# Routing rebuilt around half-precision token codes, and the neighbour product moved to the last stretch

## What was changed

- `before`, `ones`, `onehot` and the table operands become float16. A tagged copy of the one-hot (partition number and tile number, made by GpSimd) is gone: the table row itself carries the token's number as the bits of a float32, shifted so that its float16 form is exact, and is multiplied in by the comparison (`is_equal`, then `mult`). The table has 64 rows in place of 128, and the slot's token is read back by a shift and a subtraction.
- The count of earlier pairs, which GpSimd added up in `seen`, is formed by TensorE: eleven products in place of two, one of them adding the carried counts, which ScalarE copies out as `counted`.
- The layer norm's small steps are split: VectorE adds EPS and forms the shift, GpSimd raises to the power, ScalarE normalises three tiles and GpSimd the fourth.
- The order of the work in a step changes on all four engines.
- The neighbour product and its maximum move to the last stretch, which loads the normalised rows once more (512 KB a group).

```diff
@@ ACT, first stretch
                     if c:
+                        act.activation(counted[:], psP[0:1, G * E:(G + 1) * E], ACT.Copy).then_inc(count_copied[q], 1)
                         act.activation(prefix[q][:], psP[:, 0:G * E], ACT.Copy).then_inc(prefix_copied[q], 1)
                     if a:
                         ...
                             act.activation(xT[q][:, ch, :], psT[ch][:], ACT.Copy).then_inc(xT_done[q], 1)
+                    if z:
+                        act.wait_ge(norm_step[q], 3 * (i + 1))
+                        ...
+                        for t in range(LN_ACT):
+                            act.activation(xn[q][:, t, :], x_in[q][:, t, :], ACT.Identity, ...)
+                    if a:
+                        act.wait_ge(gate_done[q], i + 1)
+                        act.activation(score[q], psL[:, 0:G * E]..., ACT.Sigmoid).then_inc(score_done[q], 1)
                     if c:
                         act.wait_ge(posdot_done[q], i + 1)
                         for k in range(K2):
                             act.activation(pos_junk[:, k], posdot[:, k, :], ACT.Copy, accum_out=rec[q][:, k:k + 1])
                         ...
-                    if z:
-                        act.wait_ge(norm_step[q], 4 * (i + 1))
-                        ...
-                        for t in range(G):
-                            act.activation(xn[q][:, t, :], x_in[q][:, t, :], ACT.Identity, ...)
-                    if a:
-                        act.wait_ge(gate_done[q], i + 1)
-                        act.activation(score[q], ..., ACT.Sigmoid).then_inc(score_done[q], 1)
@@ DVE, first stretch
                     if bb:
-                        for j in range(G // 2):
-                            dve.wait_ge(gnn_done[q], G // 2 * i + j + 1)
-                            dve.reduce_max(rec[q][:, K2 + 2 * j:K2 + 2 * j + 2], psA[j]..., AX.X)
                         ...
-                        for t in range(G):
-                            dve.max_index(idx8[q][:, t, :], top8[q][:, t, :], score[q][:, t, :])
+                        find((0, 1))
+                    if z:
+                        dve.wait_ge(mv_done[q], 2 * G * (i + 1))
+                        dve.tensor_scalar(var_eps[q][:], mv[q][:, :, 1], EPS, None, ALU.add)
+                    if bb:
+                        find((2, 3))
+                    if z:
+                        dve.wait_ge(norm_step[q], 3 * i + 2)
+                        dve.scalar_tensor_tensor(norm[q][:, 1, :], mv[q][:, :, 0], -1.0, norm[q][:, 0, :],
+                                                 ALU.mult, ALU.mult).then_inc(norm_step[q], 1)
                     if bb:
                         dve.tensor_tensor(onehot[q][:], ..., ALU.is_equal).then_inc(onehot_done[q], 1)
                     if c:
-                        place(range(1, K2))
+                        for k in range(K2):
+                            dve.wait_ge(pos_done[q], K2 * i + k + 1)
+                            tile = (2 * i + q) * G + k // TOPK
+                            dve.tensor_scalar(at_pos[q][:, k, :], slot_iota[:], rec[q][:, k:k + 1],
+                                              token_value[:, bass.ds(tile, 1)], ALU.is_equal, ALU.mult)
@@ PE, first stretch
                     if a:
                         (8 transposes, as before)
-                        neighbours(0)
+                    if bb:
+                        pe.wait_ge(onehot_done[q], i + 1)
+                        pe.matmul(psP[:, 0:(G + 1) * E]..., ones[0:1, :],
+                                  counted[:].unsqueeze(1).to_broadcast([1, G + 1, E]), start=True, stop=False)
+                        for k in range(TOPK):
+                            pe.matmul(psP[:, 0:G * E]..., before[:], oh[:, :, k, :], start=False, stop=False)
+                        for later in range(1, G + 1):
+                            for k in range(TOPK):
+                                last = pe.matmul(psP[:, later * E:(G + 1) * E]..., ones[:],
+                                                 oh[:, 0:G + 1 - later, k, :], start=False, ...)
+                        last.then_inc(prefix_done[q], 1)
+                    if a:
                         (8 gate products, as before)
-                        neighbours(1)
                     if c:
-                        tabulate(range(K2 // 2))
-                    if bb:
-                        pe.matmul(psP[:, 0:G * E], before[:], mask[q]..., start=True, stop=False)
-                        pe.matmul(psP[:, 0:G * E], ones[:], seen[q]..., start=False, stop=True)
-                    if c:
-                        tabulate(range(K2 // 2, K2)).then_inc(table_done[c[1]], 1)
+                        tabulate(range(K2)).then_inc(table_done[c[1]], 1)
@@ POOL, first stretch
                     if c:
                         (posdot, as before)
                     if z:
-                        pool.tensor_tensor(var_eps[q][:], mv[q][:, :, 1], eps[:], ALU.add)
-                        pool.tensor_tensor(neg_mean[q][:], mv[q][:, :, 0], minus_one[:], ALU.mult)
+                        pool.wait_ge(norm_step[q], 3 * i + 1)
                         pool.tensor_tensor(norm[q][:, 0, :], var_eps[q][:], minus_half[:], ALU.pow)
-                        pool.tensor_tensor(norm[q][:, 1, :], neg_mean[q][:], norm[q][:, 0, :], ALU.mult)
+                        pool.wait_ge(norm_step[q], 3 * (i + 1))
+                        for t in range(LN_ACT, G):
+                            pool.tensor_scalar(xn[q][:, t, :], x_in[q][:, t, :], norm[q][:, 0, t:t + 1],
+                                               norm[q][:, 1, t:t + 1], ALU.mult, ALU.add)
-                    if bb:
-                        (mask, four seen, two tagged)
@@ last stretch: SP, PE, DVE, ACT
+                def load_rows(i, q):
+                    wait_reuse(sp, gnn_done[q], i, G // 2)
+                    sp.dma_start(rows_c[q], xn_dram[bass.ds(row0, G * D)].rearrange("(t d) n -> d t n", t=G))
@@ PE, behind the shared expert's first products of group bb
+                        pe.wait_ge(rows_loaded[q], 16 * (i + 1))
+                        wait_before(pe, gmax_done, bb, G // 2)
+                        for j in range(G // 2):
+                            pe.matmul(psA[j][:], adjT[:], rows_c[q][:, 2 * j:2 * j + 2, :]..., start=True, stop=True)
@@ DVE, behind h_lo of group bb, and at the end of the step
+                        for j in range(G // 2):
+                            dve.wait_ge(gnn_done[q], G // 2 * i + j + 1)
+                            dve.reduce_max(gmax[q][:, 2 * j:2 * j + 2], psA[j]..., AX.X)
+                    if bb:
+                        dve.tensor_scalar(added[q][:], gmax[q][:], bias[:, 0:1], 0.0, ALU.add, ALU.max)
@@ ACT
+                        act.wait_ge(added_done[q], i + 1)
                         ...
                             act.activation(pair_rows[q][:, TOPK * t, :], pair_rows[q][:, TOPK * t, :],
-                                           ACT.Identity, bias=tok_now[q][:, 0, t:t + 1], scale=tok_now[q][:, 1, t:t + 1])
+                                           ACT.Identity, bias=added[q][:, t:t + 1], scale=tok_now[q][:, 0, t:t + 1])
```

More of the change, by code:

```diff
@@ L36 @@
 G = 4
-REC = 7 * G
+REC = 6 * G
+LN_ACT = 3
+VALUE_BASE = 113 << 10
+VALUE_SHIFT = 13
 def run_stages(engine, step, depth, pairs, peeled=1):
@@ L125, in build @@
         ident = sb("ident", [P, P], F32)
-        ones = sb("ones", [P, P], BF16)
-        before = sb("before", [P, P], BF16)
-        zero = sb("zero", [P, 512], BF16)
+        ones = sb("ones", [P, P], FP16)
+        before = sb("before", [P, P], FP16)
+        zero = sb("zero", [P, 512], FP16)
         slot_iota = sb("slot_iota", [P, CAP], FP16)
         expert_iota = sb("expert_iota", [P, E], F32)
-        part_iota = sb("part_iota", [P, 1], F32)
-        tile_iota = sb("tile_iota", [P, B], F32)
+        token_id = sb("token_id", [P, B], U32)
+        token_code = sb("token_code", [P, B], U32)
+        token_value = token_code[:].bitcast(F32)
+        join = sb("join", [E, E], FP16)
+        table = sb("table", [E, CAP], FP16)
+        token_bits = sb("token_bits", [P, S * E], U32)
+        counted = sb("counted", [1, E], FP16)
         minus_half = sb("minus_half", [P, G], F32)
-        minus_one = sb("minus_one", [P, G], F32)
-        eps = sb("eps", [P, G], F32)
-        join = sb("join", [P, E], BF16)
         adj_raw = sb("adj_raw", [P, P], F32)
@@ L176, in build @@
         idx8 = sb2("idx8", [P, G, 8], U32)
[L177 to L181, removed]
+        rec = sb2("rec", [P, K2], F32)
+        onehot = sb2("onehot", [P, G, TOPK, E], FP16)
         prefix = sb2("prefix", [P, G * E], F32)
@@ L184, in build @@
         posdot = sb("posdot", [P, K2, E], F32)
-        at_pos = [work_a[q][:, 0:2048].bitcast(BF16).rearrange("p (k s) -> p k s", k=K2) for q in range(2)]
+        at_pos = [work_a[q][:, 0:2048].bitcast(FP16).rearrange("p (k s) -> p k s", k=K2) for q in range(2)]
```

(147 more changed lines are left out.)

125 lines of the change are left out of this document (35 added, 90 removed).

## The computation

```python
def gnn(x, W1, W2, b):                       # W1 = W2 = adj, [128, 128]
    A = einsum('od,bdn->bon', W1, x)
    C = einsum('od,bdn->bon', W2, x) + b[None, :, None]
    return max(relu(A[:, :, None, :] + (C - A)[:, :, :, None]), axis=-1)

def ffn(x, gate_w, w1, w3, w2, sw1, sw3, sw2):   # E=64 experts, K=2, CAP=512 slots
    xf = x.reshape(-1, 256)                      # 16384 tokens
    scores = sigmoid(xf @ gate_w.T)
    top_scores, top_idx = top_k(scores, 2)
    top_scores = 2.5 * top_scores / (top_scores.sum(-1) + 1e-20)
    pos = (rank of each token-expert pair among the pairs of its expert)
    buf[expert, pos] = the token's row, dropped where pos >= CAP
    y = (silu(buf @ w1) * (buf @ w3)) @ w2
    routed = sum over the 2 experts of top_score * y[expert, pos]
    shared = silu(xf @ sw1) * (xf @ sw3) @ sw2
    return shared + routed

x = x + gnn(layernorm(x), adj, adj, b)           # x: [128, 128, 256]
x = x + ffn(layernorm(x), ...)
```

## The kernel as it stood

| what | value |
|---|---|
| median of three runs | 1014.78 us (1014.3 to 1016.94) |
| span of the profiled execution | 1011.1 us |
| busy over the span: PE, DVE, ACT, POOL | 869.5, 772.6, 608.4, 744.3 us |
| 0 to 270 us: PE, DVE, ACT, POOL busy | 228.73, 252.84, 197.64, 207.56 us |
| 270 to 640 us: PE, DVE, ACT, POOL busy | 343.48, 266.14, 240.04, 261.88 us |
| 640 to 1011 us: PE, DVE, ACT, POOL busy | 297.28, 253.63, 170.75, 274.81 us |
| 100 to 200 us: DVE busy | 100.00 us |
| neighbour maxima on DVE, one group | 2 reductions, 1.27 us together |
| position sums on ACT, one group | 8, one each 0.24 us |
| scores on ACT, one group | 0.36 us |
| gathers of the last stretch on POOL | 8 a group, 1.07 us each; one group every 11.0 us |

### Profiler output for the unedited kernel

How to read it: one execution, slowest core, us unless ns; L and a number is a source line. 1 busy time by engine, 2 the same in 40 slices (tenths; PEclk the granted TensorE clock), 3 DMA queues, 4 the chain that set the end, 5 groups by cost and what they waited for, 6 DMA issues and landing times.

```text
span 1011.1 us, 20062 instructions
## 1 busy us (share of the span) xinstructions
PE 869.5 (86%) x4809; PEld 700.2 (69%) x4809; DVE 772.6 (76%) x1837; ACT 608.4 (60%) x1734; POOL 744.3 (74%) x917
## 2 busy tenths in 40 slices
PE   6888888888579999989999999787887788878875
PEld 4555555555268888878888888676766677767764
DVE  5999999999747777767777767377677766776756
ACT  5877777877446666666666656254455445544533
POOL 4888878888577777677777674477777777777774
PEclk9999999999779999999999999999999999999888
DMA  6655566555258888888888877667787777777765
GB/s 198 233 189 187 200 206 216 187 187 202 64 152 268 270 272 266 259 256 265 272 269 268 262 243 234 234 195 243 226 236 240 229 220 242 240 242 238 236 199 164
DMA packets 139189, 227.71 MB, mean 225 GB/s; under 512 B 15584, under 2 KB 106144, under 8 KB 139168
## 3 DMA queue, kind: packets, MB, share of 16 engines
q1 hardware_dynamic: 114592, 160.33, 45.7%
q0 software_dynamic: 24576, 67.14, 25.0%
HBM read 143.52 MB, written 83.89 MB: 225 GB/s over the span
## 4 chain that ended last, share of the span: by engine, by line
POOL 29%; PE 22%; issue 17%; DMA 5%; DVE 2%; POOLq 0%; ACT 0%; DVEq 0%; SPq 0%; ACTq 0%
POOL work_a L539 24%; PE bank L267 16%; PE bank L978 5%; POOL xn L523 5%; DMA xn<-xn_rows,token_now 4%; DVE work_a L741 1%; DMA slot_rows<-x_in 1%; DMA xn<-xn_rows,token_of 1%; PE bank L940 0%; DVE rec L714 0%; DMA work_a<-slot_rows,slot_now 0%; DVE idx L734 0%; DVE work_a L853 0%; POOLq L67 0%; DVE top L721 0%
## 5 line engine op out<-in xcount | busy, mean ns | idle before, releaser
L539 POOL DMA_INDIRECT work_a<-slot_rows,slot_now x256 | 274.8, 1073 | 103.2 <-issue 82.2
L523 POOL DMA_INDIRECT xn<-xn_rows,token_now x248 | 253.0, 1020 | 84.8 <-issue 77.7
L267 PE MATMUL bank<-xT_hi,sw_hi 128*128 128x512 f32 x256 | 112.3, 439 | 66.9 <-DVE xT_lo L874 65.5
L674 ACT ACTIVATE work_a<-work_a,tok_now 128x256 f32<-128x256 f32 x128 | 66.6, 591 | 168.8 <-DMA work_a<-slot_rows,slot_now 168.8
L853 DVE SCALAR_TENSOR_TENSOR work_a<-work_a,tok_now 128x256 f32<-128x256 f32 x128 | 60.9, 488 | 103.0 <-ACT work_a L674 102.3
L267 PEld LDWEIGHTS bank<-xT_hi,sw_hi 128*128 128x128 f32 x256 | 52.8, 206 | 83.5 <-issue 72.6
L741 DVE TENSOR_SCALAR work_a<-slot_iota,rec 128x512 bf16<-128x512 f16 x256 | 107.7, 480 | 3.6 <-ACT pos_junk L573 3.6
L822 DVE TENSOR_TENSOR work_b<-work_b,bank 128x512 f32<-128x512 f32 x64 | 44.0, 688 | 84.8 <-PE bank L267 47.2
L267 PE MATMUL bank<-xT_hi,w_hi 128*128 128x512 f32 x256 | 108.2, 423 | 0.7 <-issue 0.5
L267 PE MATMUL bank<-xT_lo,sw_hi 128*128 128x512 f32 x256 | 108.2, 423 | 0.0
L267 PE MATMUL bank<-xT_hi,sw_lo 128*128 128x512 f32 x256 | 108.2, 422 | 0.0
(11 more groups left out here) (123 smaller groups left out, 2370.8 us busy)
## 6 DMA issues: line engine op xcount, KB each, us to landing
slot_rows<-x_in SPq DMA_DIRECT2D x64, 512.0 KB
work_a<-in_L_ffn_w_dram SPq DMA_DIRECT2D x192, 128.0 KB, 2.9
x_in<-in_x_dram SPq DMA_DIRECT2D x32, 512.0 KB, 3.8
xn_rows<-xn SPq DMA_DIRECT2D x32, 512.0 KB, 4.6
xn_columns<-work_b SPq DMA_DIRECT2D x32, 512.0 KB, 5.3
xn<-xn_columns SPq DMA_DIRECT2D x32, 512.0 KB, 5.6
res<-in_x_dram SPq DMA_DIRECT2D x32, 512.0 KB, 4.8
out_dram<-res SPq DMA_DIRECT2D x32, 512.0 KB, 3.4
```

The lines of the kernel that those rows point to most:

```text
L267: last = pe.matmul(ps, wv, mv_, start=(n == 0), stop=(n == len(products) - 1))
L523: pool.indirect_dma_start(out=rows[q][:, s, :], out_offset=None, in_=xn_dram, in_offset=bass.IndirectOffsetOnAxis(ap=now[:, s:s + 1], axis ...
L539: pool.indirect_dma_start(out=pair_rows[q][:, k, :], out_offset=None, in_=y_dram, in_offset=bass.IndirectOffsetOnAxis(ap=slot_now[q][:, k: ...
L674: act.activation(pair_rows[q][:, TOPK * t, :], pair_rows[q][:, TOPK * t, :], ACT.Identity, bias=tok_now[q][:, 0, t:t + 1], scale=tok_now[q ...
```

## Measured

Change in run time: +16.1%.

The changed kernel takes 1180.24 us (median of four runs, 1171.48 to 1183.36) against 1015.86 us for the kernel before (median of four, the three runs told above among them). The ratio is 1.1606 with a 95% interval of 1.1553 to 1.1658: slower by 16%.

The account below looks back on a forecast made before the run. The prediction took a ring of waits inside a step, not VectorE's load, to bound the first stretch, with the middle unchanged and the last stretch longer: 1015 + 130 + 12 = 1157 us, range 1105 to 1220.

Parts of the forecast that it names:

- VectorE's load: First stretch: by load alone about 1 us a group less, 30 us in all; faster by over 0.3% given chance 0.07.
- a ring of waits: First stretch: waits from one-hot through TensorE and ScalarE back to VectorE's next step, 4 us longer a group, +130 us.
- The ring's length: First stretch: one round of the waits within a step, 11.7 us against 7.64 before, over some 32 groups.
- the first term: First stretch: statistics to second index search 2.5 us, then variance, GpSimd's power and shift with handovers 1.5 us.
- the moved neighbour product: Last stretch: four added TensorE passes of 0.56 us, 2.2 us a group, with row reloads; 10 to 15 us added.
- a busier TensorE: Last stretch: TensorE goes from 8.8 to 11 us a group, and its granted clock, already 0.96, may fall further.
- The fear of a slower comparison with two operations: VectorE's two-operation comparison might cost 0.3 us more each, taking 1157 us to over 1230.

## Review

### Why the prediction was right, and where its sizes were off

The kernel became slower by 16% because two lists of work were reordered so that, inside one step, each engine waits for the next in a ring: one-hot (VectorE), prefix products, gate product (TensorE), scores, position sums (ScalarE), table rows (VectorE), next step. With ScalarE's and TensorE's orders put back, and everything else of the change kept, the kernel took 997.14 us in place of 1180.24; the kernel before took 1013.34 us beside it. These two orders therefore cost some 180 us, the low clock that they bring included, and the rest of the change gains 16 us.

**That VectorE's load would not decide.** The prediction said that in the first stretch, where VectorE was busy without a gap before, its load alone would make a group some 1 us shorter, and that a ring of waits would hide this. Right: the table rows, once the first sum is there, follow each other without a gap, but VectorE waits 6.66 us of a 13.77 us step for that sum. With both orders undone VectorE's own list sets the pace again, 89.17 of 100 us busy and 0.7 to 0.8 us a step waiting for GpSimd's power in the layer norm, and a group takes 7.2 us against 7.9 before. The prediction took 7.64 us for the step before from one pair of starts; the starts alternate, and the mean is 7.9.

**The ring's members.** The prediction named the one-hot, the prefix products, the gate product, the scores, the first position sum and the table rows. Right as named: the timeline after shows each of them beginning within 0.3 us of the end of the one before it. Undoing one order alone gained more than 110 us (1063.58 us with the position sums before the normalising, 1048.12 us with the gate product before the prefix products). What the prediction did not see is that two more rings lie inside: through the scores into the next step's maxima, 9.3 us a step, and through the layer norm and ScalarE, 9.0 us a step. That is why neither order alone brings the step to 7.2 us.

**The ring's length.** Forecast 11.7 us, measured 13.77. The step that was mis-sized is the time of TensorE's part, taken at the clock of the kernel before:

| part of the ring | forecast | measured |
|---|---|---|
| statistics to the start of the one-hot | 4.0 us | 3.83 us |
| one-hot | 0.68 us | 0.69 us |
| prefix products with handovers | 1.1 us | 2.08 us |
| gate product, measured with the handover behind it | 1.89 us | 3.77 us |
| scores and first sum, forecast with the handovers | 0.9 us | 0.81 us |
| table rows until the next step starts | 3.2 us | 2.59 us |

In the first term the way to the second index search was put at 2.5 us; by its own subtraction (4.30 less 1.27, 0.33 and two searches of 0.2 us each) it comes to 2.3, which is too little to matter.

TensorE's part came to 5.85 us where 2.99 had been put, because its granted clock fell from 1.00 to 0.62 between 100 and 200 us. Products of zeros put into its two idle gaps brought the clock to 0.97, TensorE's part to 3.34 us, the step to 11.3 us and the kernel to 1119.66 us. Of the 164 us lost, some 60 are this clock, and they come only because the ring leaves TensorE idle. The prefix products were a rough guess with no row behind it and came out at about double; in the kernel with the zero products, near the full clock, they and their handovers take 1.25 us (one-hot ready at 150.16, gate product begun at 151.41), so the guess was near for the clock it assumed.

**The last stretch.** For the moved neighbour product +10 to 15 us were forecast; measured were +7.6. The prediction feared that a busier TensorE might be granted less clock. It was granted more: 0.98 with TensorE busy for 127.10 of 140 us, against 0.96 with 112.44 of 140 before. The added passes took 0.47 us each in place of the 0.56 taken from the first stretch of before, so 1.9 and not 2.2 us a group. The clock is not the reason, since it was 1.00 there between 100 and 200 us; what the reason is was not separated.

**The sum.** 1157 us was given and 1180 measured, inside the range of 1105 to 1220. The first stretch grew by 161.3 us where 130 had been put; over all of it the one-hots start 13.0 us apart in the mean, against 7.8 before, and 31 such steps make 163 us. The miss is the clock term in the ring, made smaller by faster table rows and a cheaper last stretch. The fear of a slower comparison with two operations (over 1230 us) did not come true: the median table row took 406 ns with the two operations, against 460 ns with one before.

### What to carry to other kernels

In a software pipeline in which every engine walks a fixed list once a step, follow the waits of one step from engine to engine before counting loads: if the chain comes back to its first engine inside the step, its length is the pace, and busy shares do not show it. Work for an older group (here the position sums and the gate product, whose inputs are long there) belongs ahead of work whose input the same step still has to make. Where TensorE's products lie on such a chain, size them for the lower clock as well, since the chain's own idle time can bring it down.

### What the runs showed of the hardware

- TensorE's granted clock fell with idle gaps far shorter than the step: its mean was 0.62 when TensorE was busy for 72.97 of 100 us, with gaps of 2.46 and about 1.4 us in each step of 13.77, and 0.97 when products of zeros in these gaps made that 83.91 of 100. The busy share alone does not tell the clock: with 83.24 of 100 us busy it was 0.78 (position sums before the normalising), with 79.85 it was 0.95 (gate product before the prefix products). The levels show in single products: sixteen passes of the gate product took 3.65 us in the one and 1.98 us in the other, a ratio of 1.84 for clock levels of 1.2 and 2.4 GHz. The Trainium skill, "TensorE: Matmul & The Clock Gate", Part 1, says that the throttled state is the default and activity releases it; the run with the zero products agrees, with more work giving 60 us less.
- Products of zeros are enough to hold the clock up in this kernel.
- VectorE's table rows were much more even after the change: 402 to 415 ns, median 406, against 326 to 783 ns, median 460, before, although each now does two operations. Their element type changed as well, and with both orders undone they took 394 to 1411 ns, median 403. GpSimd's busy time in the first stretch fell from about 208 us in 270 to 95 us in 430. The Trainium skill, "GPSIMD Engine Reference", section 1 (Specifications), says that GpSimd shares its SBUF interfaces with VectorE and that it contends with VectorE's instructions in a 2-port mode or with two SBUF inputs. The median is in line with it, but no run here isolated it.
